# A transformer layer with routed experts: own opening path for the near heads, second sequence's opening moved into the score steps, and zero products on TensorE

## The edit

The 32 channels of the near heads of the first sequence get a product of their own (`wnear`: q, k and the turned ones in one 128-wide product), their own rotation and split, and twelve products with 0/1 matrices (`chooser`) that lay the parts out for the scores; ScalarE copies them into `qs[0]` and `ks[0]` and adds the -1 rows as a bias. The near DMAs of the first sequence go. The second sequence's opening products are made in steps -8 to -1, its rotation at step -5, its splits on GpSimd in steps -3 to 2, its roundings in steps -2 to 1 and its v copy at step 0. Item "m" of the first group moves from step -3 to -5. The 10 zero products at the start become 14, the 10 before the scores go; three each are made in steps -4, -3 and -2, and six between the last step and the expert chunks. Loads are reordered, and two are added: the near tables (256 KB) and the 0/1 matrices.

```diff
-WARM = (10, 10)
+WARM, WARM_AT, WARM_BETWEEN = 14, {-4: 3, -3: 3, -2: 3}, 6
...
+
+OPENING_AT = {-9: (0, "v"), -8: (1, "ks"), -7: (1, "q"), -6: (1, "qs"), -5: (1, "k"), -1: (1, "v")}
+ROPE_AT = -5
+SPLIT_AT = {-3: (0, 0), -2: (1, 0), -1: (0, 1), 0: (1, 1), 1: (0, 2), 2: (1, 2)}
+ROUND_AT = {-2: (0, 0), -1: (1, 0), 0: (0, 1), 1: (1, 1)}
+COPY_V_AT = 0
...
-        at[UNITS * j - 3] = [("m", j)]
+        at[UNITS * j - 3 if j else -5] = [("m", j)]
...
         @block.sync
         def _(sp):
             sp.dma_start(xt[0][:, :], xt_in[:, 0:T]).then_inc(xt_loaded[0], 16)
-            sp.dma_start(cos[:, :], cos_in).then_inc(tables_loaded, 16)
-            sp.dma_start(wv[:, :], wv_in).then_inc(wv_loaded, 16)
+            sp.dma_start(near_table[:, :], near_in).then_inc(near_table_loaded, 16)
+            sp.dma_start(cos[:, :], cos_in).then_inc(cos_loaded, 16)
+            sp.dma_start(bits[:, :, :].rearrange("p a n -> p (a n)"), bits_in.bitcast(BF16)).then_inc(bits_loaded, 16)
             sp.dma_start(xt[1][:, :], xt_in[:, T:2 * T]).then_inc(xt_loaded[1], 16)
-            sp.dma_start(bits[:, :, :].rearrange("p a n -> p (a n)"), bits_in.bitcast(BF16)).then_inc(bits_loaded, 16)
 
...
                 sp.wait_ge(ring_freed_act, frees_before(use_no("m", j) + 1, False))
                 sp.dma_start(qs[b][MAX_SLOT:P:MAX_STEP, 2 * i:2 * i + 2, :], mrows[:, :]).then_inc(mrows_loaded, 16)
 
-            for n in range(SPLIT):
-                move_rows(sp, 0, 0, n, True)
-            for side in range(2):
-                for n in range(SPLIT):
-                    move_rows(sp, 0, side, n, False)
+            move_rows(sp, 0, 0, 0, False)
+            move_rows(sp, 0, 1, 0, False)
+            move_rows(sp, 0, 0, 1, False)
+            move_rows(sp, 0, 0, 2, False)
             set_ones(1)
             load_mrows(0)
-            for n in range(SPLIT):
-                move_rows(sp, 1, 0, n, True)
+            move_rows(sp, 1, 0, 0, True)
             move_rows(sp, 1, 1, 0, True)
...
                 last.then_inc(v_ones, 1)
             nc.gpsimd.memset(qs[1][:, :, :].bitcast(F32), 0.0)
 
-            def split(b, side):
-                split_add(pool, nc.gpsimd, b, side)
-                split_rest(pool, nc.gpsimd, b, side)
-                split_last(pool, nc.gpsimd, b, side)
-
-            split(0, 0)
+            def split(b, side, what):
+                (split_add, split_rest, split_last)[what](pool, nc.gpsimd, b, side)
+
             nc.gpsimd.memset(ks[1][:, :, :].bitcast(F32), 0.0).then_inc(rows_clear[1], 1)
-            split(1, 0)
-            split(1, 1)
+            split(0, 0, 0)
+            for what in (1, 2):
+                for side in range(2):
+                    split(0, side, what)
...
 
             pool.wait_ge(maxima_set, 1)
             for s in range(-LEAD, STEPS):
-                if ("m", (s + 4) // UNITS) in ITEM_AT_STEP.get(s + 1, ()):
-                    split_max((s + 4) // UNITS)
+                for name, j in ITEM_AT_STEP.get(s + 1, ()):
+                    if name == "m":
+                        split_max(j)
                 if s >= 0:
                     causal(s)
+                if s in SPLIT_AT:
+                    split(1, *SPLIT_AT[s])
                 if s in ROOT_AT_STEP:
                     root(*ROOT_AT_STEP[s])
                 if s in LOW_AT:
...
                                           product[:, :, 4 * odd:4 * odd + 4, :])
                 last.then_inc(v_ready, 1)
 
+            act.wait_ge(near_roped_ready, 1)
+            nc.scalar.copy(near_parts[:, 0, :], near_roped[:, :]).then_inc(near_part_ready[0], 1)
+            act.wait_ge(near_rest_ready, 1)
+            nc.scalar.copy(near_parts[:, 1, :], near_rest[:, :]).then_inc(near_part_ready[1], 1)
+
+            def copy_near(pair):
+                act.wait_ge(near_chosen, 2 * pair + 2)
+                if pair == 0:
+                    act.wait_ge(small_loaded, 16)
+                nc.scalar.copy(qs[0][:, pair, :], NEAR_BANK[pair][0]).then_inc(near_copied, 1)
+                nc.scalar.activation(ks[0][:, pair, :], NEAR_BANK[pair][1], ACT.Identity, bias=ones_row).then_inc(near_copied, 1)
+
+            copy_near(0)
             round_part(0, 0, 0)
-            move_rows(act, 0, 1, 0, True)
+            round_part(0, 1, 0)
+            copy_near(1)
             round_part(0, 0, 1)
-            move_rows(act, 0, 1, 1, True)
-            move_rows(act, 0, 1, 2, True)
             copy_v(0)
-            copy_v(1)
-            for side in range(2):
-                for n in range(2):
...
                     act.wait_ge(raw_loaded[n], 16)
                     at = slice(PIECE * piece, PIECE * piece + PIECE)
                     nc.scalar.copy((w1h, w3h)[n][:, at], raw[n][:, at]).then_inc(weights_high[n], 1)
+                if s in ROUND_AT:
+                    round_part(1, *ROUND_AT[s])
+                if s == COPY_V_AT:
+                    copy_v(1)
                 if u == 3 and j > 0 and j % 2 == 0:
                     copy_ot(j // 2 - 1)
...
 
             def keep_warm(bank, n):
                 for _ in range(n):
-                    nc.tensor.matmul(bank[:, :], noughts[:, 0:P], noughts, start=True, stop=True)
-
-            pe.wait_ge(noughts_ready, 1)
-            keep_warm(psO, WARM[0])
+                    nc.tensor.matmul(bank[:, :].rearrange("p (t k) -> p t k", t=TT), nil[:, :],
+                                     nil[:, :].rearrange("p (a k) -> p a k", a=1).broadcast_to([P, TT, P]), start=True, stop=True)
+
+            pe.wait_ge(nil_ready, 1)
+            keep_warm(psO, WARM)
+            pe.wait_ge(small_loaded, 16)
+            pe.wait_ge(xt_loaded[0], 16)
+            nc.tensor.matmul(psR[0][:, :], wnear,
+                             xt[0][:, :], start=True, stop=True).then_inc(near_product, 1)
+
+            def opening(b, name):
+                if name == "v":
+                    if b == 0:
+                        pe.wait_ge(wv_loaded, 16)
+                    pe.wait_ge(rope_ready[1], 1 if b == 0 else 4)
+                    tiles_product(OPENING_BANK[b]["v"], xt[b], wv[:, :], P).then_inc(opening_product, 1)
+                    return
+                if b and name == "ks":
+                    pe.wait_ge(xt_loaded[1], 16)
+                    pe.wait_ge(rope_ready[1], 2)
+                elif b and name in ("q", "qs"):
+                    pe.wait_ge(near_copied, 4)
+                elif b:
+                    pe.wait_ge(v_ready, 1)
+                i = names.index(name)
+                nc.tensor.matmul(OPENING_BANK[b][name], wqk[:, P * i:P * i + P], xt[b][:, :],
+                                 start=True, stop=True).then_inc(opening_product, 1)
+
             pe.wait_ge(wqk_loaded, 16)
-            for b in range(B):
-                pe.wait_ge(xt_loaded[b], 16)
-                for i, name in enumerate(names):
-                    if b and name == "ks":
-                        pe.wait_ge(rope_ready[0], 1)
-                    nc.tensor.matmul(OPENING_BANK[b][name], wqk[:, P * i:P * i + P], xt[b][:, :],
-                                     start=True, stop=True).then_inc(opening_product, 1)
-                if b:
-                    pe.wait_ge(rope_ready[0], 2)
-                else:
-                    pe.wait_ge(wv_loaded, 16)
-                tiles_product(OPENING_BANK[b]["v"], xt[b], wv[:, :], P).then_inc(opening_product, 1)
-            pe.wait_ge(v_ready, 1)
-            keep_warm(psR[0], WARM[1])
+            for name in ("q", "k", "qs", "ks"):
+                opening(0, name)
+            pe.wait_ge(chooser_loaded, 16)
+            for n in range(SPLIT):
+                pe.wait_ge(near_part_ready[n], 1)
+                if n == 0:
+                    pe.wait_ge(near_rope, 2)
+                for pair in range(2):
+                    for side in range(2):
+                        rows = slice(32 * side, 32 * side + 32)
+                        last = nc.tensor.matmul(NEAR_BANK[pair][side], chooser[rows, n, pair, :], near_parts[rows, n, :],
+                                                start=(n == 0), stop=(n == SPLIT - 1))
+                        if n == SPLIT - 1:
+                            last.then_inc(near_chosen, 1)
 
...
                 slot = psA[n % 2]
                 if n == 0:
                     pe.wait_ge(bits_loaded, 16)
+                    pe.wait_ge(near_copied, 2)
+                    pe.wait_ge(rope_ready[0], 2)
+                elif n == 2:
+                    pe.wait_ge(near_copied, 4)
+                elif n == UNITS:
                     pe.wait_ge(ones_loaded[0], 16)
-                    pe.wait_ge(rope_ready[0], 2 * B)
-                    pe.wait_ge(rope_ready[1], 2 * B)
-                    pe.wait_ge(v_ready, B)
                 elif n == UNITS * GROUPS:
                     pe.wait_ge(ones_loaded[1], 16)
-                if u == 0 and i < 2:
+                if u == 0 and 0 < i + b and i < 2:
```

(150 more changed lines are left out.)

25 lines of the change are left out of this document (11 added, 14 removed).

## The program it belongs to

```python
# x: (16, 512, 128); 16 heads of width 8; 16 experts (top 4 of the top 2 of 4 groups), inner width 64
qkv = x @ Wqkv + bqkv; q, k, v = split(qkv); q, k = rope(q), rope(k)
weights = softmax(causal(q @ k.T * 8 ** -0.5)); att = (weights @ v) @ Wproj + bproj
x = layernorm(x + att)
c = gate(x)                                # expert weights per token, 4 of 16 nonzero
y = einsum(silu(x @ w1) * (x @ w3), w2, c) + (silu(x @ ws1) * (x @ ws3)) @ ws2
out = layernorm(x + y)
```

## Baseline

| | |
|---|---|
| time before, median of 3 | 169.4 us (168.1 to 169.63) |
| profiled execution | 167.64 us, span of its slowest core 165.9 us |
| busy: PE, DVE, ACT, POOL | 134.7, 98.2, 75.4, 75.7 us |
| one rotation step on DVE (128x512) | 0.75 us |
| copy of 128x512 on ACT | 0.6 us |
| chain of waits: from 105.91 us, "issue" before the first weighted chunk on GpSimd | 7.95 us |

### Its profile

The page is one execution under the profiler, slowest core; times in us unless marked ns, Lnnn a source line. Parts: engine busy times, 40 slices in busy tenths (PEclk is TensorE's granted clock), DMA queues, the critical chain, the costliest instruction groups (busy, mean ns, idle before and its releaser), DMA issues.

```text
span 165.9 us, 3127 instructions; the slowest of 8 cores (156.4 to 165.9 us)
## 1 busy us (share of the span) xinstructions
PE 134.7 (81%) x1156; PEld 83.3 (50%) x1157; DVE 98.2 (59%) x204; ACT 75.4 (45%) x146; POOL 75.7 (46%) x128
## 2 busy tenths in 40 slices
PE   7279955459999999989967996972999969999850
PEld 2035522236454544445514342662988848887850
DVE  5315947698998988987960343340274734734631
ACT  0301132207787967889788258630027524163001
POOL 8204196624455456848798223005367160545011
PEclk9956999555899999999995799997599999999995
DMA  3820135302144323040500000099300007960002
GB/s 67 253 79 0 44 99 150 107 5 54 47 137 135 104 86 118 32 150 0 150 0 4 0 0 5 12 226 209 65 0 4 2 10 214 211 135 15 0 0 63
DMA packets 9968, 12.42 MB, mean 75 GB/s; under 512 B 1968, under 2 KB 6704, under 8 KB 9936
## 3 DMA queue, kind: packets, MB, share of 16 engines
q1 hardware_dynamic: 8800, 11.21, 26.3%
q10 hardware_dynamic: 1152, 1.00, 2.0%
HBM read 8.34 MB, written 0.59 MB: 54 GB/s over the span
## 4 chain that ended last, share of the span: by engine, by line
PE 47%; issue 14%; ACT 12%; POOL 10%; DVE 8%; DMA 6%; POOLq 1%; ACTq 0%; DVEq 0%
PE psO L867 10%; PE psR L856 8%; ACT probs L670 6%; PE psO L915 5%; DMA wqk<-in_wqk 5%; PE psA L819 3%; PE psA L826 3%; PE psA L717 2%; POOL roped L379 2%; PE psR L728 2%; PE psA L788 2%; PE psA L719 2%; PE psA L718 2%; POOL rest L386 2%; PE psR L915 2%
## 5 line engine op out<-in xcount | busy, mean ns | idle before, releaser
L670 ACT ACTIVATE probs<-psR 128x512 f32<-128x512 f32 x80 | 42.6, 600 | 17.0 <-PE psR L856 16.9
L527 POOL TENSOR_SCALAR_AFFINE_SELECT probs<-probs 128x512 f32<-128x512 f32 (+1 forms) x40 | 21.9, 550 | 27.4 <-ACT probs L670 21.9
L819 PE MATMUL psA<-ks,qs 64*128 64x128 bf16 (+3 forms) x128 | 21.6, 332 | 4.2 <-DMA ks<-parts 2.0
L867 PE MATMUL psO<-probs,v 128*18 128x512 f32 (+3 forms) x256 | 23.9, 452 | 0.0
L972 DVE TENSOR_REDUCE mx<-psA 128x2 f32<-128x1024 f32 x16 | 19.6, 1224 | 6.9 <-PE psA L826 6.5
L687 ACT ACTIVATE silus<-psA 128x512 f32<-128x512 f32 x18 | 10.7, 598 | 27.9 <-PE psA L719 27.9
L856 PE MATMUL psR<-qs,ks 64*128 64x128 bf16 (+3 forms) x128 | 21.0, 329 | 1.9 <-ACT probs L670 1.2
L915 PE MATMUL psO<-w2c,a 128*128 128x128 f32 x96 | 14.6, 293 | 6.2 <-POOL a L401 5.5
L826 PE MATMUL psA<-bits 64*128 64x64 bf16 (+1 forms) x256 | 18.9, 220 | 0.0
L826 PEld LDWEIGHTS psA<-bits 64*128 64x128 bf16 x256 | 14.8, 104 | 5.7 <-issue 1.8
L915 PEld LDWEIGHTS psO<-w2c,a 128*128 128x128 f32 x96 | 13.2, 203 | 7.9 <-POOL a L401 6.1
(11 more groups left out here) (139 smaller groups left out, 239.3 us busy)
## 6 DMA issues: line engine op xcount, KB each, us to landing
probs<-bounce_c SPq DMA_DIRECT2D x2, 640.0 KB, 8.4
qs<-parts SPq DMA_DIRECT2D x12, 96.0 KB, 2.2
ks<-parts SPq DMA_DIRECT2D x12, 96.0 KB, 2.4
a<-in_w SPq DMA_DIRECT2D x2, 576.0 KB, 3.8
qs<-bounce_c SPq DMA_DIRECT2D x2, 512.0 KB, 6.0
ks<-bounce_c SPq DMA_DIRECT2D x2, 512.0 KB, 9.6
w2c<-in_w SPq DMA_DIRECT2D x1, 576.0 KB, 3.9
xt<-in_xt SPq DMA_DIRECT2D x2, 256.0 KB, 7.5
```

Source lines behind the costliest of these rows:

```text
L527: nc.gpsimd.affine_select(out=at, in_=at, compare_op=ALU.is_ge, fill=0.0, base=0, pattern=pattern, channel_multiplier=-1).then_inc(causal_ ...
L670: nc.scalar.activation(probs[:, j % 2, 2 * u + half, :], ring_bank("b", 2 * s + half)[:, :], ACT.Exp, scale=SCALE).then_inc(ring_freed_act, 1)
L819: nc.tensor.matmul(slot[:, T * half + at:end], qs[b][rows, pair, P * qt:P * qt + P], ks[b][rows, pair, 0:P * qt + P], start=True, stop=False)
L867: last = nc.tensor.matmul(psO[32 * hq:32 * hq + TWO, P * kt:T], v[j // GROUPS][:, kt, 4 * (j % GROUPS) + hq, :], probs[:, j % 2, unit, at: ...
```

## A guess before measuring

The prediction took a serial opening to bound the kernel, with TensorE the limit behind it. Far rows 4.3, moved work -1, clock in the steps 1.5 and at the experts 1 sum to 5.8 us: 163.6 us, between 160.3 and 167.2.

## Timing with the edit

Change in run time: -3.1%.

The changed kernel takes 163.57 us (median of 4, 162.4 to 163.98) against 168.75 us for the kernel before (median of 4): a ratio of 0.9688, 95% interval 0.9598 to 0.9778, faster. When the same two kernels were run again, beside the last two experiments, they gave 165.39 and 167.81 us: 0.9857, interval 0.9795 to 0.9919. So the change is faster both times, by 5.2 us and by 2.4 us; the second interval does not settle whether by more than 2%. A median here is of all executions, and a ratio only of those in which neither half of the chip ran markedly behind the other at a lower clock, so a ratio is not the quotient of two medians. The profiled execution took 163.29 us, its slowest core 161.6 us.

What follows compares the result with a forecast made beforehand.

Steps and rivals of the forecast that it cites:

- the opening is a serial chain: Kernel opening: where the change acts, the kernel is bound by serial work before the first score, then at 25.21 us.
- a shift of the steps is carried to the end: Behind the opening: TensorE is the limit, busy 19.35 of 20 us from 40 to 60 us, so earlier steps stay earlier.
- the first score would start 5 to 6 us early: Opening: near heads go first, their product ends near 10.2 us, and the first score comes at 18.5 to 20 us.
- the second group of heads and its far rows limit the gain: First score needing far rows: their DMA arrives at 27.5 to 28.5 us instead of 32.26 us, gaining about 4.3 us.
- the moved work costs 1 us: First steps: second sequence's products, ropes and splits cost TensorE about 5 us, mostly in waits; ScalarE and GpSimd charged 1 us.
- the nine zero products in the steps are worth 1.5 us by the clock: Three steps: dummy products lift TensorE's clock from 0.50 between 32 and 40 us, worth 1.5 us.
- the six zero products ahead of the experts: Start of the expert chunks: the 7.95 us wait chain is not shortened, but the clock, 0.79 there, gives perhaps 1 us.
- the sum: Whole kernel: 4.3 - 1 + 1.5 + 1 = 5.8 us gained, so 163.6 us.
- The case for a slower kernel: Opening and steps: far rows no earlier, second sequence and nine dummies delay steps 2 us; 171.5 us, 0.05 for over 1% slower.

Runs made afterwards that it cites:

- the last two experiments: The changed kernel unedited, 165.39 us, ratio 0.9857; and it with the second sequence's q and k products and rotation ahead of the first score again, 167.94 us.

## Looking back

### Why the prediction was right, and where its terms were off

The main cause of the measured gain is that the scores start without the second sequence. With its four products for q and k and its rotation on VectorE moved behind the first scores, the first of the second scores (those with the maxima subtracted) began at 30.9 us in the mean of eight cores instead of 34.4 us. With these products and the rotation put ahead of the first score again, and all else of the change kept, VectorE's first reduction started 5.6 us later, the first score that needs the far rows (those of the second group of heads, which DMAs move) came at 29.1 us, against 24.9 us in the changed kernel and 29.8 us before, and the second scores began at 36.0 us. Its one execution that can be compared took 167.94 us, as long as the kernel before beside it (167.07 to 167.81 us in four executions) and longer than the changed one (164.21 to 165.67 us in four). So the gain is gone in the time as well, though one execution gives no interval. The new zero products are not the cause: the moved work without any of them gave a ratio of 0.9836, the whole change run again 0.9857, and the zero products on the kernel before 0.9952. The near heads' own product and their 0/1 products are what lets the first sequence start alone; by themselves they brought 0.7 us at the first score with far rows. Whether the second sequence could be moved with the old row DMAs for the near heads was not tried, nor was the moving of the splits of the first sequence's k from VectorE to GpSimd and ScalarE, so their shares are open.

- That the opening is a serial chain and that a shift of the steps is carried to the end: right. All but 0.9 us of the 3.5 us at the second scores is still there at the last copy of the maxima, 50 us later (83.3 to 80.7 us in the mean).
- That the first score would start 5 to 6 us early, at 18.5 to 20 us (from 25.21 us that is 5.2 to 6.7 us): too little. It started at 14.96 us instead of 25.21 us on core 0. The forecast had the near heads' product end at 10.2 us and 8.3 to 9.8 us of work behind it; on core 0 that product ended at 7.9 us, and the rest took 7.1 us.
- That the second group of heads and its far rows limit the gain, by a wait that a DMA ends: right on half of the cores. The first score of that group came at 24.9 us in the mean instead of 29.8 us, a gain of 4.9 us where 4.3 us were forecast; on core 0, from which the forecast was read, it came at 25.37 instead of 32.26 us, a gain of 6.9 us. A DMA of those rows ended its wait on four cores, for 0.45 to 0.95 us. On the other four it came right behind the product that brings the maxima back, which the change has put ahead of it; that product waited 1.55 us, for the split of the maxima on GpSimd and the second sequence's rotation on VectorE, which ended 0.1 us apart.
- That the moved work costs 1 us: too little, as far as it can be told apart. Of the 4.9 us gained at the first score with far rows 2.6 us were left at the last copy of the maxima: this stretch took the mean core 55.7 us instead of 53.5 us. In the kernel with the moved work and no new zero products it took 56.1 us, so the zero products are not what made it longer. Only 0.9 us of the 2.2 us came behind the start of the second scores (49.8 instead of 48.9 us).
- That the nine zero products in the steps are worth 1.5 us by the clock: wrong. They did hold the clock, 1.00 from 24 to 32 us on seven cores; without them it was 0.57 to 0.91 there. But there VectorE was the busier engine (7.07 of these 8 us on core 0, with its reductions and the rotation), and the second scores began at 31.2 us without the nine and at 30.9 and 31.5 us with them. The kernel had a ratio of 0.9801 (0.9708 to 0.9895) to the kernel before without them, and 0.9688 and 0.9857 with them. On the one core where the clock had fallen in spite of them they stood in the way: three took 1.46 us instead of 0.82 us, and the second scores came at 33.94 us, 3.1 us later than on any other core of that profile. Without the nine and at a clock of 0.64, a core began them at 30.27 us. The Trainium skill, "TensorE: Matmul & The Clock Gate", Part 1, says that back-to-back products of 512 columns start 426.7 ns apart at 1.2 GHz and 215.7 ns at 2.4 GHz. By that page three would differ by 0.63 us between the two levels, as an estimate; this trace has 1.46 - 0.82 = 0.64 us, and agrees.
- That the six zero products ahead of the experts leave the wait for the weights but give about 1 us back by the clock: about right in size, by the profiles. The wait was 7.37 us instead of 7.95 us on the slowest core, and 7.45 to 8.51 us in four other profiles with the six, so it is not shorter by them. The stretch from the first weighted chunk to the end took 50.7 and 50.6 us in the mean core of two profiles of the changed kernel and 51.7 us without the six. The other two pairs differ less: 50.8 against 51.2 us (the changed kernel without the nine, the moved work alone), and 51.3 against 51.8 us on the kernel before. In time as a whole this was not shown with an interval.
- What the sum left out: a fall of the clock in the steps near 84 us, which took part of the gain back. From 84 to 92 us it stood at 0.50 for at least 2 us on five of eight cores of the changed kernel and on three of the kernel before. From the last copy of the maxima to the first weighted chunk the five took 27.2 to 29.2 us and the other three 24.2 to 25.2 us. Two cores of that profile show the fall alone. Stretches of core 0:

```profile
84.00:88.00 4.00, 4.00 (x18) 1.55 (x18) 0.85 (x3) 1.29 (x3) 0.93 (x2) 0.50 0.00 0
88.00:92.00 4.00, 4.00 (x27) 1.37 (x28) 0.45 (x2) 1.37 (x5) 0.41 (x1) 0.50 0.00 0
```

and of core 4, where the columns are the same (PE and its instructions first, PEclk third from the end):

```profile
84.00:88.00 4.00, 4.00 (x40) 1.68 (x39) 1.29 (x5) 1.88 (x4) 1.29 (x3) 1.00 0.00 0
88.00:92.00 4.00, 3.51 (x24) 1.65 (x23) 2.67 (x16) 2.65 (x7) 1.11 (x2) 1.00 0.00 0
```

Both cores had the same step 0.1 us apart at 83.5 us (the transposes of the attention sums) and the transposes of the expert weights at 96.65 and 93.15 us: 3.4 us lost at 0.50, in which core 0 got 45 products done and core 4 64. Ahead of it TensorE had been busy for 2.51 and 2.86 of 4 us on the one core, 2.51 and 2.65 on the other. From the last copy of the maxima to the first weighted chunk the mean core took 27.0 us instead of 25.9 us, so 1.1 us was given back there. The moved work without any new zero product has the fall on six of eight cores, so these products do not bring it; why it comes on more cores than before, the runs do not tell.

In the mean core the sum reads: 4.9 us gained at the first score with far rows, 2.2 us lost up to the last copy of the maxima, 1.1 us lost up to the first weighted chunk, 1.1 us gained behind it, together 2.7 us (161.0 to 158.3 us), where the forecast added 4.3 - 1 + 1.5 + 1 = 5.8 us. In time it was 5.2 us, from 168.75 us; the forecast subtracted from 169.4 us. The time is that of the slowest core, and there the gain was 4.3 us (165.9 to 161.6 us). The core from which the forecast was read was the latest of the eight at the second scores before the change (37.21 us, when the earliest was at 32.18 us), and part of its lateness was taken for the kernel's. So that the time of 163.57 us lies beside the forecast 163.6 us is partly luck: its terms were off in both directions, and run again the same kernel took 165.39 us. The two sets of runs differ in the gain by more than their intervals (0.9688 and 0.9857); why, the runs do not tell. The case for a slower kernel (far rows no earlier and 2 us of delay, which from 169.4 us is 171.4 and not 171.5 us) did not come, as the far rows came earlier on every core of the changed kernel.

### What to carry to other kernels

When one batch element's first result waits for another's preparation, move the second's preparation behind the first's start and check it against a copy that has everything but the move: here the head start of 8.5 us at the first score came to 3.5 us where the long steps start, and to nothing once the second sequence stood ahead again. Zero products that hold TensorE's clock can pay only where TensorE sets the pace behind them; here, beside VectorE's slower reductions, nine of them raised the clock in the profile and saved no time that the runs show. Read several cores before a core's own lateness is taken for the kernel's.

### What was not expected of the hardware

Cores of one chip with the same program were 5 us apart at the second scores before the change (32.18 to 37.21 us). After it seven of eight were within 1 us (29.81 to 30.80 us). And two cores with nearly the same busy time on TensorE behind them (2.51 of 4 us on both from 76 to 80 us) got different clocks (0.50 and 1.00 from 84 to 92 us), which cost the one 3.4 us. The clock's levels in these stretches were the two of 0.50 and 1.00.
